# Loads reordered, a projection and the scores' stores moved back, and every second relu of the score tiles moved to VectorE

### What does this kernel compute?

```python
def layernorm(x): return (x - x.mean(-1)) / sqrt(x.var(-1) + 1e-5)

# layer 0
head = (adj > 0); head = head / max(sqrt(sum(head * head, -1)), 1e-12)
inc  = adj + head
x    = layernorm(x + (inc @ x) / inc.sum(-1))
# layer 1 (adj_a = adj_b = adj)
s_a    = adj @ x
attn_a = sigmoid(concat(s_a, x) @ Wa.T + ba)
attn_b = sigmoid(concat(s_a, x) @ Wb.T + bb)
h      = x @ W_sa
scores = (h @ a_sa[:D])[:, None] + (h @ a_sa[D:])[None, :]
e      = where(adj != 0, exp(-leaky_relu(scores, 0.01)), 0)
x_a    = (e / (e.sum(1) + 1e-5)) @ h
x_b    = adj @ (x @ W_gcnb) + b_gcnb
out    = layernorm(x + sigmoid(attn_a * x_a + attn_b * x_b))
```

### Which lines change?

- Loads: the second quarter of x comes in two halves, as the first did, and the fourth quarter is issued before the second half of block 2 instead of after it. Each half of the first two quarters of x is converted by itself, and in the first two quarters of block 0 (four tiles each) the products with the converted x go by halves of two tiles, counts ("ph") ahead of sums ("hh"). VectorE instead of ScalarE converts the first quarter of block 0. TensorE makes 17 instead of 20 filling transposes.
- The projection of block 0 stands after the second half product of block 2 instead of before it; ScalarE converts it after the count of block 4.
- The third and fourth stores of score rows are issued after the column loads of pairs 8 and 12, and read back after those of pairs 10 and 14 (before: 3 and 5, and 3 and 6).
- The second relu of each pair is a `tensor_scalar` (add, max) on VectorE.
- The split of the columns of pair 4 is moved ahead of the loop, the conversion of the first group's sums ahead of the exps (ScalarE) and the mask (VectorE) of the same step, and in the tail one score product stands between two gated projections.

```diff
...
+            def load_x_pieces(q):
+                a, b, c = q * QT, q * QT + QT // 2, (q + 1) * QT
+                sp.dma_start(x1[:, a:b, :], x[:, a:b, :]).then_inc(x_first[q], 16)
+                sp.dma_start(x1[:, b:c, :], x[:, b:c, :]).then_inc(x_in[q], 16)
+
             load_piece(0)
-            sp.dma_start(x1[:, 0:QT // 2, :], x[:, 0:QT // 2, :]).then_inc(x0_in, 16)
-            sp.dma_start(x1[:, QT // 2:QT, :], x[:, QT // 2:QT, :]).then_inc(x_in[0], 16)
+            load_x_pieces(0)
             load_piece(1)
-            load_x(1)
-            sp.wait_ge(direct_in[0], 16)
+            load_x_pieces(1)
+            sp.wait_ge(x_in[0], 16)
             load_part(1, 0)
-            sp.wait_ge(x_in[0], 16)
+            sp.wait_ge(direct_in[1], 16)
             load_part(0, 1)
+            sp.wait_ge(x_first[1], 16)
             load_x(2)
             sp.wait_ge(x_in[1], 16)
             sp.dma_start(wt[:, :, :], wt_sa).then_inc(wt_in, 16)
             sp.dma_start(a_col[:, :, :], a_cols).then_inc(a_in, 16)
             load_part(2, 0)
             sp.wait_ge(part_in[1][0], 16)
+            load_x(3)
+            sp.wait_ge(part_in[0][1], 16)
             load_part(2, 1)
-            sp.wait_ge(part_in[0][1], 16)
-            load_x(3)
             sp.wait_ge(x_in[2], 16)
             load_part(1, 1)
             sp.wait_ge(part_in[2][0], 16)
...
             for m in range(NP):
                 load_pair(m)
-                if m == 3:
-                    store_left(2)
-                    spread_left(2)
-                if m == 5:
-                    store_left(3)
-                if m == 6:
-                    spread_left(3)
+
+                if m in (8, 12):
+                    store_left(m // 4)
+                if m in (10, 14):
+                    spread_left((m - 2) // 4)
                 if m >= PG and m % PG == PG - 1 and m // PG < NG:
...
 
-            def first_x_to_hi():
-                act.wait_ge(x0_in, 16)
-                nc.scalar.copy(x_hi[:, 0:QT // 2, 0:D], x1[:, 0:QT // 2, :]).then_inc(xhi0_first, 1)
-                act.wait_ge(x_in[0], 16)
-                nc.scalar.copy(x_hi[:, QT // 2:QT, 0:D], x1[:, QT // 2:QT, :]).then_inc(xhi_done, 1)
-
-            direct_hi(0, 0, 1)
-            first_x_to_hi()
+            def x_pieces_to_hi(q):
+                a, b, c = q * QT, q * QT + QT // 2, (q + 1) * QT
+                act.wait_ge(x_first[q], 16)
+                nc.scalar.copy(x_hi[:, a:b, 0:D], x1[:, a:b, :]).then_inc(xhi_first[q], 1)
+                act.wait_ge(x_in[q], 16)
+                nc.scalar.copy(x_hi[:, b:c, 0:D], x1[:, b:c, :]).then_inc(xhi_done, 1)
+
+            x_pieces_to_hi(0)
...
                 x1_to_hi(b - 2)
                 split_hi(b + 1, 0)
-                h_to_hi(b - 2)
+                if b > 2:
+                    h_to_hi(b - 2)
                 if b + 2 < NB:
                     positives(b + 2)
+                if b == 2:
+                    h_to_hi(0)
...
             def relus(m):
+
                 g, kp = m // PG, m % PG
                 once(act, elo_done, m - 1)
                 if m == 1:
                     act.wait_ge(inc_done, ALL_PARTS)
                 act.wait_ge(slrow_in, 16 * (g + 1))
-                for j in range(2):
-                    if g == 0:
-                        act.wait_ge(nodecols_done, 2 * kp + j + 1)
-                    nc.scalar.activation(e[m % 2][:, j, :], sl_rows[:, g * GN:(g + 1) * GN], ACT.Relu,
-                                         bias=nodecols[:, 2 * kp + j, RIGHT:RIGHT + 1]).then_inc(relu_done, 1)
+                if g == 0:
+                    act.wait_ge(nodecols_done, 2 * kp + 1)
+                nc.scalar.activation(e[m % 2][:, 0, :], sl_rows[:, g * GN:(g + 1) * GN], ACT.Relu,
+                                     bias=nodecols[:, 2 * kp, RIGHT:RIGHT + 1]).then_inc(relu_done, 1)
 
...
             exp_hi(1)
             exps(2)
 
             for m in range(NP):
                 g, kp = m // PG, m % PG
-                if m + 4 < NP - 1:
+                if 4 < m + 4 < NP - 1:
                     cols_hi(m + 4)
                 if m + 4 == NP - 2:
                     cols_hi(NP - 1)
...
                     final(g - 1)
                 if m + 2 < NP:
                     exp_hi(m + 2)
+                if m == 4:
+                    agg_to_hi(0)
                 if m + 3 < NP:
                     exps(m + 3)
                 if m == 4:
                     left_factors()
-                if kp == 4:
+                if kp == 4 and g > 0:
                     agg_to_hi(g)
                 if kp in (6, 7) and m < NP - 1:
                     gate_pair(2 * g + kp - 6)
...
 
             def direct_lo(b, q, n):
-                dve.wait_ge(hi0_done[b], q + n)
+                if b == 0 and q == 0:
+                    dve.wait_ge(hi0_first, 1)
+                else:
+                    dve.wait_ge(hi0_done[b], q + n - (b == 0))
                 t = quarters(q, n)
                 nc.vector.tensor_tensor(lo_0[b][:, t, :], as_tiles(b, t), hi_0[b][:, t, :].bitcast(F32),
                                         ALU.subtract).then_inc(lo0_done[b], n)
+
+            def first_hi():
+                nc.vector.tensor_copy(hi_0[0][:, quarters(0, 1), :], as_tiles(0, quarters(0, 1))).then_inc(hi0_first, 1)
 
             def direct_count(b):
                 dve.wait_ge(posacc_done, b + 1)
...
                                         ALU.subtract).then_inc(ctlo_done, 1)
 
+            def relu(m):
+                g, kp = m // PG, m % PG
+                once(dve, elo_done, m - 1)
+                if m == 1:
+                    dve.wait_ge(inc_done, ALL_PARTS)
+                dve.wait_ge(slrow_in, 16 * (g + 1))
+                if g == 0:
+                    dve.wait_ge(nodecols_done, 2 * kp + 2)
+                nc.vector.tensor_scalar(e[m % 2][:, 1, :], sl_rows[:, g * GN:(g + 1) * GN],
+                                        nodecols[:, 2 * kp + 1, RIGHT:RIGHT + 1], 0.0, ALU.add, ALU.max).then_inc(relu2_done, 1)
+
...
             layer_norm_moments(L)
             cols_lo(2)
+            relu(0)
             normed(L)
+            relu(1)
             mask(0)
             h_rest(L - 1)
             cols_lo(3)
             turned_x1_lo(L)
             mask(1)
             exp_lo(0)
+            relu(2)
             h_rest(L)
+            cols_lo(4)
             exp_lo(1)
             mask(2)
 
...
                 if kp == 0 and g > 0:
                     combine(g - 1)
-                if m + 4 < NP - 1:
+                if m + 3 < NP:
+                    relu(m + 3)
+                if 4 < m + 4 < NP - 1:
                     cols_lo(m + 4)
                 if m + 4 == NP - 2:
                     cols_lo(NP - 1)
@@ -899,13 +934,15 @@
                     exp_lo(m + 2)
                 if kp == 0 and g > 0:
                     sigmoid_sum(g - 1)
+                if m == 4:
+                    agg_to_lo(0)
                 if m + 3 < NP:
                     mask(m + 3)
                 if kp == 0 and g > 0:
                     moments(g - 1)
                 if kp == 1 and g > 0:
                     finish(g - 1)
-                if kp == 4:
+                if kp == 4 and g > 0:
                     agg_to_lo(g)
                 if kp in (6, 7) and m < NP - 1:
                     gated_neighbours(2 * g + kp - 6)
...
 
 
-                for kind in ("hh", "ph", "lh", "pl", "hl"):
-                    if kind == "hh":
-                        pe.wait_ge(hi0_done[b], q + 1)
-                        if q == 0:
-                            pe.wait_ge(xhi0_first, 1)
+                all_four, halves = slice(q * QT, (q + 1) * QT), [slice(q * QT + i * QT // 2, q * QT + (i + 1) * QT // 2) for i in range(2)]
+                first = [(k, t) for t in halves for k in ("ph", "hh")] if b == 0 and q < 2 else [("ph", all_four), ("hh", all_four)]
+                for kind, tiles in first + [("lh", all_four), ("pl", all_four), ("hl", all_four)]:
+                    if kind == "ph":
+                        pe.wait_ge(pos0_done[b], q + 1)
+                        if tiles.stop - tiles.start < QT and tiles.start == q * QT:
+                            pe.wait_ge(xhi_first[q], 1)
                         else:
                             pe.wait_ge(xhi_done, q + 1)
-                    if kind == "ph":
-                        pe.wait_ge(pos0_done[b], q + 1)
+                    if kind == "hh":
+                        if b == 0 and q == 0:
+                            pe.wait_ge(hi0_first, 1)
+                        else:
+                            pe.wait_ge(hi0_done[b], q + 1 - (b == 0))
                     if kind == "lh":
                         pe.wait_ge(lo0_done[b], q + 1)
                     if kind == "pl":
                         pe.wait_ge(xlo_done[q], QT)
-                    for t in range(q * QT, (q + 1) * QT):
-                        if t == QT // 2 and kind == "hh":
```

(41 more changed lines are left out.)

### Where does the old version spend its time?

One profiled execution on the slowest core, in us unless ns is written; L12 is line 12 of the kernel. 1 busy time (PEld: TensorE's weight loads), 2 busy tenths in 40 slices (PEclk: granted clock), 3 DMA queues, 4 the chain that ended last, 5 costly groups with the idle time before them and its releaser, 6 DMA issues.

```text
span 351.8 us, 6502 instructions
## 1 busy us (share of the span) xinstructions
PE 337.8 (96%) x2460; PEld 319.8 (91%) x2460; DVE 274.2 (78%) x478; ACT 264.4 (75%) x364; POOL 58.8 (17%) x113
## 2 busy tenths in 40 slices
PE   8898999999999999998998999999999999999992
PEld 7898999999999999987987989899999899898892
DVE  3578988888888888786678658987669976688775
ACT  4668677888888873869889849988869998497630
POOL 1317133222322222220000001100003000020012
PEclk9999999999999999999999999999999999999999
DMA  7967333353375103344733311441302623111001
GB/s 237 360 226 238 122 121 122 120 150 130 133 115 197 60 1 126 115 91 75 156 106 115 119 60 61 160 143 60 119 2 92 208 76 105 61 62 60 2 15 45
DMA packets 13662, 40.14 MB, mean 114 GB/s; under 512 B 3392, under 2 KB 5568, under 8 KB 11968
## 3 DMA queue, kind: packets, MB, share of 16 engines
q1 hardware_dynamic: 13632, 39.74, 35.6%
HBM read 37.63 MB, written 2.11 MB: 113 GB/s over the span
## 4 chain that ended last, share of the span: by engine, by line
PE 70%; DVE 12%; DMA 10%; ACT 3%; issue 2%; POOL 1%; POOLq 0%; SPq 0%; ACTq 0%; DVEq 0%
PE e_acc L937 13%; PE e_acc L939 13%; PE e_acc L938 13%; PE agg L937 6%; PE agg L938 5%; PE agg L939 5%; DMA sl_scratch<-nodecols 3%; PE e_acc L933 3%; PE agg L933 3%; DMA rows<-adj_t 3%; DVE e_lo L781 2%; PE g_out L937 2%; PE g_out L939 2%; PE g_out L938 2%; DMA rows<-adj 2%
## 5 line engine op out<-in xcount | busy, mean ns | idle before, releaser
L939 PE MATMUL e_acc<-h_hi,e_lo 128*128 128x258 f32 x256 | 72.3, 282 | 0.0
L938 PE MATMUL e_acc<-h_lo,e_hi 128*128 128x258 f32 x256 | 72.3, 282 | 0.0
L937 PE MATMUL e_acc<-h_hi,e_hi 128*128 128x258 f32 x256 | 72.2, 282 | 0.0
L937 PE MATMUL e_acc<-x_hi,blk_hi 128*128 128x256 f32 x224 | 64.2, 286 | 0.0
L939 PE MATMUL e_acc<-x_hi,blk_lo 128*128 128x256 f32 x224 | 63.0, 281 | 0.0
L938 PE MATMUL e_acc<-x_lo,blk_hi 128*128 128x256 f32 x224 | 62.8, 280 | 0.0
L781 DVE TENSOR_TENSOR e_lo<-e,e_hi 128x1024 fp32r<-128x1024 f32 x32 | 39.1, 1223 | 20.5 <-ACT e_hi L525 20.4
L937 PE MATMUL agg<-ct_hi,x_hi 128*128 128x512 f32 x128 | 50.4, 394 | 2.4 <-DVE agg_lo L787 1.4
L939 PE MATMUL agg<-ct_hi,x_lo 128*128 128x512 f32 x128 | 50.1, 392 | 0.0
L938 PE MATMUL agg<-ct_lo,x_hi 128*128 128x512 f32 x128 | 50.1, 391 | 0.0
L938 PEld LDWEIGHTS e_acc<-h_lo,e_hi 128*128 128x128 f32 x256 | 48.4, 189 | 1.1
(11 more groups left out here) (125 smaller groups left out, 653.5 us busy)
## 6 DMA issues: line engine op xcount, KB each, us to landing
c<-adj_t SPq DMA_DIRECT2D x32, 512.0 KB, 3.3
rows<-adj SPq DMA_DIRECT2D x13, 1024.0 KB, 4.8
x<-x SPq DMA_DIRECT2D x3, 512.0 KB, 6.6
rows<-adj_t SPq DMA_DIRECT2D x3, 512.0 KB, 5.8
out<-z SPq DMA_DIRECT2D x3, 512.0 KB, 3.2
rows<-adj SPq DMA_DIRECT2D x2, 512.0 KB, 6.9
sl_rows<-sl_scratch SPq DMA_DIRECT2D x4, 256.0 KB, 5.7
w_f<-w_cat SPq DMA_DIRECT2D x1, 520.0 KB, 6.1
```

The source lines that it names most:

```text
L937: nc.tensor.matmul(dst, hi, mv_hi, start=start, stop=False)
L938: nc.tensor.matmul(dst, hi, mv_lo, start=False, stop=False)
L939: return nc.tensor.matmul(dst, lo, mv_hi, start=False, stop=stop)
```

### How fast was the old version?

| what | before |
|---|---|
| time, three runs | 352.50, 352.76, 355.59 us; median 352.76 us |
| profiled execution | 353.63 us; span of the trace 351.8 us, TensorE clock 0.998 |
| busy in the span | PE 337.8 us (96%), DVE 274.2 (78%), ACT 264.4 (75%), POOL 58.8 (17%) |
| relu on ScalarE (L503), 128x512 | 64 times, 716 ns each |
| exp on ScalarE (L515), 128x512 | 64 times, 716 ns each |
| one-source tensor_scalar on VectorE (L692), 128x512 | 0.43 us |
| DMA from 12 to 20 us | busy share 0.98, 352 GB/s |
| first product on TensorE (L988) | starts at 5.75 us |
| loads of `x`, from the second quarter on | 512 KB each |

### What did the forecast say?

TensorE, busy for 337.8 of 351.8 us, was taken to bound the kernel. From 352.8 us, 0.1 lost in the opening, 2.4 won in the middle and 0.5 in the tail gave 350.0 us, range 347.6 to 352.0.

### What happened to the run time?

New time over old: 1.0184, so slower.

The changed kernel takes 359.29 us (median of 4 runs, 356.71 to 360.59) against 352.98 us for the kernel before: a ratio of 1.0184 with a 95% interval of 1.0145 to 1.0222. It is slower by 1.8%, where 350.0 us had been forecast.

A forecast was written before the change was run, and what follows sets the result against it.

The forecast's parts named there:

- Opening: Work up to block 1's transpose: 0.3 us and 0.6 us won, 1.0 us lost, so 0.1 us lost net.
- the term for the late half block: Loads: 512 KB of x ahead of block 2's second half, 1.5 us at 352 GB/s; counted as 1.0 us lost.
- Start: First loads: halves of x and three fewer filling transposes should win about 0.6 us.
- Relus: Middle, per pair: 0.72 us of ScalarE's work handed over against about 0.43 us on VectorE, helping remove TensorE's waits.
- The forecast's own way to a slower kernel: Half block costs 0.5 us more, relus 1.7 us at two group changes each: 353.9 us; over 1% slower, chance 0.05.
- Projection: Block 0's projection, moved later, no longer waits; the next transpose waits for block 1: 0.3 of 1.5 us won.
- Middle: Score store moved back, ScalarE relieved, first sums converted earlier: waits of 1.0 and 1.4 us go, 2.4 us won.
- Tail: End of the kernel: spreading the two projections wins 0.5 us.

### Why was the prediction wrong?

The forecast was 350.0 us, a small gain; the kernel became slower by 1.84% (interval 1.45 to 2.22%).

**The main cause is two parts of the change, and putting both back takes the loss away: ratio 1.0004 (0.9978 to 1.0029).** One is the load of the fourth quarter of x put ahead of the second half of block 2; done alone to the kernel before, it gave 354.25 us against 352.07 us (1.0055, 1.0032 to 1.0078). The other is the relu on VectorE: with the load order put back but that relu left there the kernel took 354.07 us (1.0054, 1.0031 to 1.0078), half a per cent above the kernel with both put back.

**Opening: the term for the late half block was mis-sized.** The forecast saw that 512 KB of x ahead of the half block delay what VectorE makes of it and after it (count, scale, rests of x), and priced this at 1.0 us lost, with 0.1 us lost in the opening all told. In the trace of the changed kernel the half block was counted 2.9 us later (20.43 for 17.49 us), TensorE waited 3.3 us, and then ran at half the granted clock (0.50 from 25 to 30 us). The second transpose of normed rows (block 1's) came 5.06 us later. The forecast counted the 512 KB alone; that SyncE would also issue the half block later, behind its wait for another half block (at 12.37 instead of 10.16 us), is not in its sum. Seven traces set the delay and the clock apart:

| kernel | half block counted from, us | transpose of block 1, us | clock, 25 to 30 us |
|---|---|---|---|
| before | 17.49 | 39.47 | 1.00 |
| both put back | 17.79 | 39.55 | 1.00 |
| as changed, measured again | 18.88 | 40.62 | 1.00 |
| changed, with 18 filling transposes in TensorE's wait | 20.72 | 42.48 | 1.00 |
| both relus back on ScalarE, loads as changed | 19.63 | 42.66 | 0.66 |
| the swap of the two loads alone | 19.84 | 43.09 | 0.66 |
| as changed, first trace | 20.43 | 44.53 | 0.50 |

Where the clock stays up, the delay of the block is handed on nearly one to one (3.23 us late, 3.01 us lost with the wait filled). Where it falls, the loss is some 1 to 2 us more: 3.19 us for 2.14 us late, 3.62 us for 2.35 us late, and 5.06 us for 2.94 us late. This share of the clock is read from the traces alone: in the times, the kernel with the wait filled was no faster than the changed kernel beside it (357.58 against 356.45 us). The forecast of 1.5 us for the transfer is near the delay in the second trace of the changed kernel (1.39 us late); the fall of the clock was not thought of at all. The Trainium skill ("TensorE: Matmul & The Clock Gate", section "What's actually happening") gives 1.2 GHz for an idle array; the granted 0.50 behind the wait agrees.

**Start: the 0.6 us were not won.** Loads of x in halves and fewer filling transposes were to win 0.6 us at the start. The first product on TensorE started at 5.65 instead of 5.75 us. With the load order and the relus put back, TensorE's waits there were only split differently (0.35 and 0.66 us for the converted x and 0.45 us for the rests of a block of `adj`, instead of 1.09 and 0.33 us for the converted x), and the transpose of block 1 came at 39.55 us, level with 39.47 us before.

**Relus: taken as won for ScalarE and as room on VectorE.** In the forecast's sum they cost nothing. The price of 0.43 us each was near (0.45 to 0.49 us). The forecast's own way to a slower kernel, VectorE held up at the changes of groups, was the right place, but its chance was put far too low, and most of the mechanism is another. The relu is the instruction after VectorE's variances, and GpSimd's operation on them then took 3.74 us instead of 1.07 us in ten of the fifteen such operations in the five traces with the relu there, and 0.33 us in the other five. With both relus on ScalarE the operation took 1.07 or 1.08 us in every trace. A group with 3.74 us is 0.7 to 0.8 us longer (48.62 against 47.90 us in one and the same trace) and one with 0.33 us is not. So at these changes it is not the added work of VectorE, which is the same in both. The added work does cost ahead of the last group's gated projections: there TensorE waits 0.8 us for the rests of the sums even where the last of GpSimd's operations took 0.33 us, 1.3 us where it took 3.74 us, and not at all with both relus on ScalarE in the same tail.

**Projection: right.** Of the 1.5 us ahead of the first projection, 0.3 us were to be won by moving it back. The 1.5 us ahead of the first projection became a wait of 1.2 us ahead of the next transpose, for block 1's normed rows, as the forecast said.

**Middle: right in the traces, not found in the times.** 2.4 us were to come from the stores of scores moved back and ScalarE relieved; the stretch from the transpose of block 1 to the first gated projection (39.47 to 194.67 us in the kernel before) is 2.88 us shorter in the trace, and both its waits are gone. It takes 152.3 to 152.5 us in all seven traces with the stores in their new place, and 154.4, 155.2 and 157.2 us in the three with the old. But the kernel with both causes put back, which keeps the stores' new place, times level with the kernel before. Its trace gives 0.7 us back in a new wait for the gated sums near 200 us. The two traced executions of the kernel before, 353.63 and 356.12 us, lie above its medians (352.98 and 351.87 us), so its usual run may wait less than they show. In the second of them the granted clock fell to 0.66 (190 to 195 us) behind a wait of 1.8 us for the first sums' rests; in the first it stayed at 1.00 behind 1.4 us. How much of the middle's gain a usual run has stays open.

**Tail: wrong in sign.** Spreading the two projections was to win 0.5 us. The second of them now ends later, and the third waits for its gated sum 1.1 us instead of 0.4 us, in every trace with the new order. With the load order and the relus put back, the 0.5 us wait for the last sums' rests is gone, but the stretch from the third group's first gated projection to the end is 61.9 us against 61.5 us before: 0.5 us lost.

### What carries over to other kernels?

An order of loads "by need" has to be checked against the program of the engine that uses them: here x landed earlier, but VectorE made its rests only after the count of the block that it had pushed back, and moving that one instruction ahead took TensorE's wait for them away in the trace; the time was 1.0094 of the kernel before, against 1.0184 and 1.0120 of the changed kernel in two measurements, and only the first of them is clearly above it. An exchange of two loads also exchanges the waits between them, and so the time at which each is issued. Price a wait of TensorE with what its clock does afterwards, not by its length alone: here it fell behind waits of 1.8, 2.3, 2.5 and 3.3 us, and stayed up behind waits of 0.9, 1.1 and 1.4 us. Before work is moved to VectorE because it has free time, look for small GpSimd operations that start beside the new place and are waited for.

### What was not expected of the hardware?

- One and the same GpSimd operation on 128x4 values, started 0.17 us after the start of the same VectorE instruction, took 0.33 us or 3.74 us, even within one trace. The long one ended with an unbroken run of four VectorE instructions. The Trainium skill ("SBUF — State Buffer", section "SBUF: two separate sides") says that VectorE and GpSimd share a pair of ports under an exclusive lock, and that the loser blocks fully. The 3.74 us agree with a blocked GpSimd, here across four VectorE instructions in a row; that the lock is the cause was not tested, and why it is let in between two VectorE instructions in one case and not in the other, no run here shows.
- With the same order of loads the half block was counted from 18.88, 19.63, 20.43 and 20.72 us in four traces, 17.49 us in the kernel before. The time of issue does not set the spread: issued at 12.92 us it landed at 18.88 us, issued at 12.37 us at 20.43 us. What does was not settled.
